# A new head, 24 weight places and a two-half f16 mix in the last image

## The diff under test

Three places change.

The head. The image is loaded in two halves and the convolution and GELU of image 0 run by halves; the constants' loads move partly to ScalarE's queue. The projection reads the image itself and one cast interior mask, with no staging copies, two position tiles at a time. The norm constants are computed behind two taps of the first half.

```diff
-                            pe.wait_ge(staged, 2 * (n * POS_TILES + i) + 2)
-                            out = bank[i % 4]
-                            for k, step in enumerate(CORNER):
-                                nc.tensor.matmul(out[:, k * C:(k + 1) * C], stage[:, i % 4, step:step + P],
-                                                 cst["w_in"][:], start=(k == 0), stop=False, skip_group_check=True)
-                            nc.tensor.matmul(out[:], inside[:, i % 4], bias_parts, start=False, stop=True,
...
+                            for h in (i, i + 1):
+                                for k, step in enumerate(CORNER):
+                                    nc.tensor.matmul(bank[h % 4][:, k * C:(k + 1) * C],
+                                                     image[:, h * P + step:(h + 1) * P + step], cst["w_in"][:],
+                                                     start=(k == 0), stop=False, skip_group_check=True)
...
+                    def feature_half(n, h):
+                        act.wait_ge(conv_done, h + 1)
+                        act.wait_ge(bn_ready, 1)
+                        part = slice(h * HALF_ROWS * W, (h + 1) * HALF_ROWS * W)
+                        S.activation(sel[:, part], wide[:, part], ACT.Gelu, bias=bn_bias[:, 0:1], scale=bn_scale[:, 0:1])\
+                            .then_inc(feat_made, 1)
...
+                                    if h == 0 and k == 2:
+                                        bias_parts_and_norm()
```

```diff
+ALL_SLOTS = 24
+def slots_of(n):
+    return ALL_SLOTS if n == N - 1 else SLOTS
...
+        def slot(n, i):
+            k = i % slots_of(n)
+            return ring[:, k] if k < SLOTS else spare[:, (k - SLOTS) * HID:(k - SLOTS + 1) * HID]
...
-                        for i in range(SLOTS):
+                        for i in range(slots_of(n)):
                             load_weights(n, i)
```

```diff
+                    if n == N - 1:
+                        for a in range(CH):
+                            for e, v in ((Ehi, vhi), (Ehi, vlo), (Elo, vhi)):
+                                mm = nc.tensor.matmul(bank[3 + a // 2][0:TT, (a % 2) * V1:(a % 2 + 1) * V1],
+                                                      e[0:k, g % DEEP, a * TT:(a + 1) * TT], v[0:k, t, :],
+                                                      start=(t == 0 and a % 2 == 0 and e is Ehi and v is vhi),
+                                                      stop=(t == KT - 1 and e is Elo), skip_group_check=True)
...
+                            S.activation(Efull[0:k, g % DEEP], bank[g % 2][0:k, 0:CT], ACT.Exp)
+                            S.activation(Ehi[0:k, g % DEEP], bank[g % 2][0:k, 0:CT], ACT.Exp).then_inc(E_ready.sem, 1)
...
+                for a, b in SPLIT:
+                    S.copy(vhi[:, a:b], val[:, a:b]).then_inc(val_cast, 1)
...
+                        V.tensor_tensor(vlo[:, a:b], val[:, a:b], vhi[:, a:b], ALU.subtract).then_inc(val_split, 1)
...
+                        V.tensor_tensor(Elo[0:k, g % DEEP], Efull[0:k, g % DEEP], Ehi[0:k, g % DEEP], ALU.subtract)\
+                            .then_inc(E_split, 1)
...
-                        for g in range(2):
+                        lead = LEAD if n == N - 1 else 2
+                        for g in range(lead):
                             score(n, g)
```

More of the change, by code:

```diff
@@ L27 @@
 XPAD = POS + WP + 2
-STAGE = P + WP + 1
+HALF_ROWS = H // 2
+HALF_COLS = (HALF_ROWS + 2) * WP
+HALF_TILES = (HALF_COLS - WP - 1) // P // 2 * 2
 TILES = T // P
@@ L106, in __init__, with project, copy @@
         self.begin = self.load + (20 if n else 12)
[L107 to L112, removed]
+        self.tile = 3.6 if n else 1.3
+        self.tap = 1.6 if n else 1.7
+        self.half = self.begin + 9 * self.tap + 3
+        self.feat = self.begin + (64 * self.tap + 4 if n else self.tile * (POS_TILES + 2) + 0.1)
+    def project(self, i):
+        return self.begin + self.tile * (i + 1.1)
+    def copy(self, i):
+        return self.begin + self.tile * (i - i % 2 + 3 + 0.3 * (i % 2))
 def last_tile_of(n, j):
@@ L173, with landed_of @@
     PLANS.append(Plan(n, PLANS[-1] if n else None))
+def slots_of(n):
+    return ALL_SLOTS if n == N - 1 else SLOTS
+def landed_of(n, i):
+    uses = (n * 2 * EXPERTS // SLOTS if i % slots_of(n) < SLOTS else 0) + i // slots_of(n)
+    return i % slots_of(n) // QUADS, 16 * QUADS * (uses + 1)
 def chunk_view(dram, n, j):
@@ L289, in images @@
         ring = sb("ring", [P, SLOTS, HID])
+        spare = got[:].rearrange("p s k c -> p (s k c)")
+        LEAD, DEEP = 5, CHUNKS
+        vhi, vlo = (spare[:, k * 2048:k * 2048 + KT * V1 // 2 + 1].bitcast(F16)[:, 0:KT * V1]
+                    .rearrange("p (a c) -> p a c", a=KT) for k in range(2))
+        Ehi, Elo = (spare[:, 4096 + k * 2048:4096 + k * 2048 + DEEP * CT // 2].bitcast(F16)
+                    .rearrange("p (s t) -> p s t", s=DEEP) for k in range(2))
+        Efull = wide[:].rearrange("p (s t) -> p s t", s=DEEP)
+        SPLIT = ((0, 4), (4, KT))
+        def slot(n, i):
+            k = i % slots_of(n)
+            return ring[:, k] if k < SLOTS else spare[:, (k - SLOTS) * HID:(k - SLOTS + 1) * HID]
         hb = sb("hb", [P, HID])
@@ L319, in images @@
         interior12 = xt[0:12, 0:IT].rearrange("p a c -> p (a c)")
-        stage = flat[:, 9 * C:9 * C + 4 * STAGE].rearrange("p (s k) -> p s k", s=4)
+        inside = flat[0:12, 9 * C:9 * C + POS // 2].bitcast(BF16)
         patch = ring[:, 0:4].rearrange("p s (g k c) -> p s g k c", g=GROUPS, k=4)
@@ L337, in images @@
         bn_root, bn_ready = sem("bn_root"), sem("bn_ready")
-        staged = sem("staged")
+        half_landed = sem("half_landed")
+        inside_ready = sem("inside_ready")
+        half_stored = sem("half_stored")
         projected = sem("projected")
@@ L427, in images @@
         pooledT_ready = sem("pooledT_ready", 1)
-        w_landed = [sem(f"w_landed{s}") for s in range(SLOTS)]
+        w_landed = [sem(f"w_landed{s}") for s in range(ALL_SLOTS // QUADS)]
         w_used = sem("w_used")
@@ L452, in images @@
         mix_step = sem("mix_step", STEPS)
+        val_cast = sem("val_cast")
+        val_split = sem("val_split")
+        E_split = sem("E_split")
         mix_copied = sem("mix_copied", CHUNKS)
@@ L484, in load_image, with store_patch, store_half, store_rest @@
                         sp.dma_start(image[:], io["xT"][n]).then_inc(image_landed, 16)
-                    yield -300.0
[L486 to L490, removed]
+                    def store_patch(n, i):
+                        sp.wait_ge(patch_copied, n * POS_TILES + i + 1)
+                        sp.dma_start(patch_table[ds((n * POS_TILES + i) * P, P), :],
+                                     patch[:, i % 4].rearrange("p g k c -> p (g k c)"))\
+                            .then_inc(patch_stored[i % 4], 16)
+                    def store_half(n, i):
+                        sp.wait_ge(feat_made, 1)
+                        sp.dma_start(feat_dram[:, ds(0, HALF_ROWS * W)], sel[:, 0:HALF_ROWS * W]).then_inc(half_stored, 16)
+                    def store_rest(n, i):
+                        sp.wait_ge(feat_made, 2)
+                        sp.dma_start(feat_dram[:, ds(HALF_ROWS * W, HW - HALF_ROWS * W)], sel[:, HALF_ROWS * W:HW])\
+                            .then_inc(feat_stored, 16)
+                    def store_feat(n, i):
+                        sp.wait_ge(feat_made, n + 2)
+                        sp.dma_start(feat_dram[:, ds(n * HW, HW)], sel[:]).then_inc(feat_stored, 16)
+                    yield -300.0
+                    sp.dma_start(cst["dw_w"][:], io["dw_w"]).then_inc(half_landed, 16)
+                    sp.dma_start(image[:, 0:HALF_COLS], io["xT"][0][:, 0:HALF_COLS]).then_inc(half_landed, 16)
+                    sp.dma_start(image[:, HALF_COLS:XPAD], io["xT"][0][:, HALF_COLS:XPAD]).then_inc(image_landed, 16)
                     for name in names:
@@ L496, in feeds @@
                             yield at.load
-                            sp.wait_ge(conv_done, 1 + (n - 1) * CHUNKS)
-                            sp.wait_ge(staged, 2 * n * POS_TILES)
+                            sp.wait_ge(conv_done, 2 + (n - 1) * CHUNKS)
+                            sp.wait_ge(projected, n * POS_TILES)
                             load_image(n)
[L500 to L515, removed]
+                        steps = [(at.copy(i) + 1.0, store_patch, i) for i in range(POS_TILES)]
+                        if n:
+                            steps.append((at.feat + 1, store_feat, 0))
+                        else:
+                            steps += [(at.half + 1, store_half, 0), (at.feat + 1, store_rest, 0)]
@@ L517, in fronts @@
+                        for now, step, i in sorted(steps, key=lambda x: x[0]):
+                            yield now
+                            step(n, i)
                 def fronts():
                     for t in range(TILES):
-                        yield gathered_at(t - 5) + 10
```

(156 more changed lines are left out.)

80 lines of the change are left out of this document (37 added, 43 removed).

## The computation

```python
# layer 0: projection, depthwise convolution, bilinear gathers (4 groups x 9 points x 4 corners)
xp = x @ w_in + b_in
h = gelu(batch_norm(depthwise_conv3x3(x) + dw_b))
offset, mask = h @ w_off + b_off, softmax(h @ w_msk + b_msk)
y = dcn_core(xp, offset, mask) @ w_out + b_out      # gathers from xp
...                                                 # layer norms, MLP
# layer 1: group norm, 3x3 convolution
# layer 2: kv attention, then 64 experts with top-8 tokens each
pooled = einsum('bked,bke->bed', gathered, topv)
h = gelu(einsum('ebd,edh->ebh', [pooled, 1], weight1))      # (64, 129, 512)
out = einsum('ebh,eho->ebo', [h, 1], weight2)               # (64, 513, 128)
# layer 3: attention without projections, 3136 x 3136 per image, then a router
scores = einsum('bsd,btd->bst', x, x)
t = t + einsum('bst,btd->bsd', softmax(scores), x)
t = t + router_top2_of_8(t)
```

## Baseline

| what | before |
|---|---|
| median time of 3 runs | 9625.45 us (9621.88 to 9629.92) |
| profiled execution: time, span | 9632.62 us, 9630.8 us |
| busy share: GpSimd, VectorE, TensorE matmul, ScalarE | 69%, 65%, 64%, 28% |
| mean granted TensorE clock | 0.778 of full speed |
| chain that ended last: GpSimd gathers | 56% of the span |
| first gather, end of last gathered tile | 72.9 us, 8917.9 us |
| first expert weight block used, last one | 9107.8 us, 9216.7 us |
| last image's layer 3 attention begins, ends | 9266 us, about 9594 us |
| exponential of 448 columns on ScalarE | 0.54 us alone, 0.99 us for two in a row |

### Profiler output for the unedited kernel

The page is one execution under the profiler, slowest core; times in us unless marked ns, Lnnn a source line. Parts: engine busy times, 40 slices in busy tenths (PEclk is TensorE's granted clock), DMA queues, the critical chain, the costliest instruction groups (busy, mean ns, idle before and its releaser), DMA issues.

```text
span 9630.8 us, 104241 instructions
## 1 busy us (share of the span) xinstructions
PE 6176.6 (64%) x33916; PEld 4252.0 (44%) x33916; DVE 6235.1 (65%) x14589; ACT 2678.7 (28%) x6234; POOL 6692.4 (69%) x7062
## 2 busy tenths in 40 slices
PE   4545355776656765676567765577656765667778
PEld 3433233554335533454335543455335543355456
DVE  6777565667656666667666666567766677566424
ACT  3333221322222322322223222223223222223222
POOL 5777777777777777777777777777777777777000
PEclk7656577888778877788778887788778877788889
DMA  4444325222342225222252224322252223422220
GB/s 151 132 131 138 100 67 190 65 63 70 110 143 61 63 70 181 73 61 73 62 191 61 63 69 141 112 63 62 68 192 62 64 70 98 155 61 63 74 79 7
DMA packets 583624, 905.73 MB, mean 94 GB/s; under 512 B 154256, under 2 KB 307728, under 8 KB 581020
## 3 DMA queue, kind: packets, MB, share of 16 engines
q0 software_dynamic: 225792, 462.87, 17.0%
q1 hardware_dynamic: 357288, 436.19, 13.5%
HBM read 788.36 MB, written 97.26 MB: 92 GB/s over the span
## 4 chain that ended last, share of the span: by engine, by line
POOL 56%; issue 19%; PE 12%; DVE 9%; ACT 2%; DMA 1%; SPq 0%; POOLq 0%; DVEq 0%; ACTq 0%
POOL got L610 56%; PE bank L762 3%; DVE samp L1344 3%; DVE got L1342 2%; PE bank L751 2%; PE bank L690 2%; PE bank L955 1%; PE bank L620 1%; DMA ring<-in_e_w 0%; DVE xt L1560 0%; DVE st L1367 0%; PE back_bank L680 0%; PE bank L858 0%; ACT hT L1036 0%; DVE wide L1237 0%
## 5 line engine op out<-in xcount | busy, mean ns | idle before, releaser
L610 POOL DMA_INDIRECT got<-patch_table,idx x7056 | 6689.9, 948 | 2221.9 <-issue 2149.2
L762 PE MATMUL bank<-rows,wide 128*112 128x129 f32 (+1 forms) x11200 | 1641.5, 294 | 416.0 <-ACT wide L1168 415.6
L762 PEld LDWEIGHTS bank<-rows,wide 128*112 128x112 f32 (+1 forms) x11200 | 1505.8, 192 | 741.9 <-ACT wide L1168 508.2
L1344 DVE TENSOR_REDUCE samp<-got 128x128 f32<-128x4608 f32 x196 | 1553.8, 7928 | 6.7
L1342 DVE TENSOR_TENSOR got<-got,front_bank 128x4608 f32<-128x4608 f32 x196 | 970.3, 4950 | 649.6 <-DMA got<-patch_table,idx 648.4
L1168 ACT ACTIVATE wide<-bank 128x448 f32<-128x448 f32 (+1 forms) x1400 | 741.5, 542 | 1366.0 <-PE bank L751 1362.4
L751 PE MATMUL bank<-uq,flat 128*128 128x448 f16 (+1 forms) x2800 | 1053.6, 377 | 2.4 <-ACT uq L1056 2.4
L1560 DVE SCALAR_TENSOR_TENSOR xt<-bank,share,xt 112x128 f32<-112x128 f32 x1792 | 627.1, 350 | 312.6 <-PE bank L955 261.2
L955 PE MATMUL bank<-c_r_w,u4T 128*112 128x512 f32 x896 | 544.0, 707 | 433.7 <-DVE xt L1560 260.1
L751 PE MATMUL bank<-flat 128*128 128x448 f16 (+1 forms) x1400 | 527.6, 377 | 0.0
L638 PE MATMUL front_bank<-c_w_om,featT 128*128 128x108 f32 x392 | 108.7, 369 | 566.1 <-issue 559.3
(11 more groups left out here) (233 smaller groups left out, 9067.3 us busy)
## 6 DMA issues: line engine op xcount, KB each, us to landing
ring<-in_e_w SPq DMA_DIRECT2D x1024, 256.0 KB
got<-patch_table,idx POOLq DMA_INDIRECT x7056
patch_table<-ring SPq DMA_DIRECT2D x224, 256.0 KB, 2.7
rows<-in_xT SPq DMA_DIRECT2D x8, 1822.0 KB, 9.3
features<-sel SPq DMA_DIRECT2D x8, 1568.0 KB, 5.8
featT<-features SPq DMA_DIRECT2D x196, 64.0 KB
xin<-in_x SPq DMA_DIRECT2D x196, 64.0 KB
x_dram<-x SPq DMA_DIRECT2D x196, 64.0 KB
```

The lines of the kernel that those rows point to most:

```text
L610: pool.indirect_dma_start(got[:, t % 2, k], None, table, bass.IndirectOffsetOnAxis(ap=idx[:, t % 3, k:k + 1], axis=0))\
L762: mm = nc.tensor.matmul(bank[3 + a // 2][0:TT, (a % 2) * V1:(a % 2 + 1) * V1], E[0:k, g % 4, a * TT:(a + 1) * TT], val[0:k, t, :], start=( ...
L1344: V.tensor_reduce(samp[:].rearrange("p (g c) -> p g c", g=GROUPS), got[:, s].rearrange("p (g k) (q c) -> p g c (k q)", g=GROUPS, q=4), AX. ...
```

## Timing with the edit

New time over old: 0.9957, so close to no change.

The changed kernel takes 9584.66 us (median of 6 runs, 9576.77 to 9589.08) beside 9624.8 us before (6 runs): a ratio of 0.9957, 95% interval 0.9944 to 0.997. It is faster by 40 us, where the terms of the prediction had summed to 75 and its number stood for 70.

What follows compares the result with a forecast made beforehand. Gathers were taken to bound the kernel from 73 to 8918 us, so only head (-13), experts (-28) and attention (-34) counted: -75 us, a few taken off for stalls. Forecast 9555 us, range 9533 to 9600.

Steps and rivals of the forecast that it cites:

- What bounds the kernel: Whole kernel: gathers bound it from 73 to 8918 us; staging copies saved for images 1 to 7 are worth nothing.
- The head: Before the first gather: half-image start and no GELU block end 28 tiles near 57 us, first gather near 60: about -13 us.
- The experts: Last image's expert blocks: 24 in place beforehand, 104 left at 351 GB/s, about 81 us in place of 109: -28 us.
- The size of the mix: Each attention step of layer 3: twelve f16 matmuls take 0.66 us in place of 0.88, 0.22 us less.
- The rival: Attention mix: f16 weight loads every 0.11 us make twelve take 1.3 us, attention 70 us longer, kernel near 9655; slower overall: 0.08.
- The step that failed: Layer 3 attention: 0.22 us less a step over 175 steps gives -38 us, ScalarE and VectorE staying under the new 1.23.
- The start: Start of the last image's attention: splitting the values before the first mix costs about 4 us, leaving -34.
- few us: Ends of the attention's chunks: a few us taken off the summed gain of 75 us for stalls of ScalarE.

## Looking back

### Why the prediction was right in direction and nearly twice too large

**What bounds the kernel** was right: the gathers fill the time from the head to the last tile, and only the head and the tail of the last image moved.

**The head** was forecast at -13 us: without the GELU in the way, the tiles run through and the first gather starts near 60 us. It started at 59.35 in place of 72.93 us, -13.6, and at up to 62.5 in the traces of the variants. How the gain divides among the halved GELU, the copies that are gone and the earlier start of the tiles (13.6 us in place of 15.9) was not tried.

**The experts** were forecast at -28 us: 104 blocks left to load at 351 GB/s, 81 us in place of 109. They took 78.6 us in place of 108.9, -30.3, and 27.4 MB were moved in that time in place of 31.6. With 24 places the second stage moves 341 GB/s in place of 245.

**The size of the mix** was right: in each step of the attention twelve f16 matmuls were forecast at 0.66 us in place of 0.88 for four f32 ones, and took 0.68. The rival, that weight loads of 112 columns come only every 0.11 us and make the twelve take 1.3 us, did not come true: one matmul followed the other every 57 ns.

**The step that failed** is that 0.22 us less work a step would be 0.22 us less time, 38 us over 175 steps, because "ScalarE needs 1.0 us and VectorE about 0.5 us a step, both under the new 1.23". That compares busy times, and no engine is overloaded: in a chunk (25 steps) of 48.4 us VectorE is busy 33.7 and ScalarE 26.4; a subtraction took 0.62 us where 0.5 was forecast, which is still under the step. But the two work through their instructions in order, and both also carry the routing of the chunk before (router and experts), a long chain back and forth between three engines. The forecast had nothing for that. TensorE's work in a chunk fell by 4.6 us and its idle time rose by as much, from 1.6 to 6.1 us, of which 5.9 were spent at routing instructions that waited for VectorE. The main cause is the 25 subtractions of 0.62 us a chunk in VectorE's queue: without them, with TensorE's and ScalarE's work kept, a chunk fell from 48.1 to 44.8 us and the attention from 327.8 to 306.6 us. For example, the routing's first VectorE instruction started 1.5 us behind the copy that it reads, and 0.1 us behind it both before the change and without the subtractions. Whether the subtractions' own work or their waiting for exponentials costs more was not separated. The rival cause was that the routing's places are counted in steps, which are now shorter. With the subtractions gone and the steps as short as ever, idle time halved, to 2.95 us a chunk, so that is not the main cause; and moving the routing later shortened a chunk by 2.3 us with the f16 mix and by 1.0 with the f32 mix, so 1.3 us a chunk may be its part. What remains of the idle time may hang in part on the doubled exponentials: VectorE waits 1.8 us for the router's own, in place of 0.3 before; that was read from one wait, not tried by itself.

**The start**, where the values are split into halves before the first mix, was forecast to cost 4 us. The first mix followed the first score after 6.8 us in place of 2.2, which is 4.6 us more; some of that is the scores of three more steps, which now stand ahead of it. The first chunk took 40.5 us after 39.9, though its 25 steps were 0.2 us shorter each, at a granted clock of 0.92 in place of 0.96.

Taken together, head and experts make -44 us and the attention -2, with 3 us lost between them where the granted clock was 0.66 in place of 0.74 (in the six traces that stretch took from 49.3 us, at a clock of 0.78, to 53.0, at 0.66). That fits the measured -40 (interval -29 to -54). With the new head and weight places but the f32 mix, the kernel took 9577 us, no longer than the changed kernel's 9585: the f16 mix paid nothing with the routing where the change leaves it. With the routing moved later the kernel with the f16 mix took 9567 us, and the one with the f32 mix 9577 again (one run).

The range held the time because it reached well up from the sum, not because this loss was foreseen: that part is luck. The "few us" taken off for stalls of ScalarE at the chunks' ends were the right kind of cost, but 4.5 us a chunk, and on VectorE.

### What to carry to other kernels

Work that is moved off a busy engine lands in another engine's queue. Before counting it as free because that engine's busy share is low, look for what stands behind it there: a chain with another engine waiting at its end pays for each added instruction, and for each wait of that instruction as well. When a stage gets shorter on paper and its chunks keep their length, compare the idle time of the bounding engine before and after, and ask at which instructions it is spent.

### What the runs showed of the hardware

f16 matmuls of 129 columns, each behind a recorded load of 112 weight columns, followed one another every 57 ns (12 in 0.68 us in the first chunk's free-running steps, at a granted clock of 1.00), though each load is recorded with 130 ns; 129 columns at the rate of the f16 scores (448 in 0.19 us) are 55 ns, so the loads were hidden. The Trainium skill, page "TensorE: Matmul & The Clock Gate", section "Back-to-back issue gap", gives about 81 ns for a sustained pair at 128 columns, and its section "LDWEIGHTS (loading the stationary operand)" a load time of columns / 1.2, an estimate of 93 ns for 112; the trace differs from both, and the measurement decides.

VectorE held routing work that was ready for 1.5 us behind a subtraction that waited 0.86 us for its operand and then ran. The Trainium skill, same page, section "Architectural detail: the array is 16× 32×32, not 1× 128×128", calls the queues of ScalarE and VectorE strictly first in, first out; the trace agrees.
